# First mixture's results: two scattered rows per token instead of contiguous stores and gathers

### What does this kernel compute?

```python
x = x + _L0_gnn_ref(_layernorm(x), adj, ...)     # x: (64, 128, 128) float32
x = x + _L0_ffn_ref(_layernorm(x), gamma, beta, Wr, br, W1, b1, W2, b2)
x = x + _L1_gnn_ref(_layernorm(x), adj, adj, W_q, W_k, W_v, W_e, W_o)   # attention, 8 heads
x = x + _L1_ffn_ref(_layernorm(x), ...)          # attention with rotary embedding, then a second mixture

# _L0_ffn_ref, the first mixture: 8 experts, 2 per token
xn = (x - mu) * rsqrt(var + EPS) * gamma + beta
top_vals, top_idx = top_k(xn @ Wr + br, 2)
w = softmax(top_vals)
for e in range(8):
    h = gelu(xn @ W1[e] + b1[e])
    y = y + (h @ W2[e] + b2[e]) * w_full[..., e, None]
```

### Which lines change?

1. The graph layer writes each row's target, 2 x token + which expert, into the index column of `rows`.
2. In the first mixture SyncE fetches rows and weights with plain DMAs at an address read into a register (weights for every tile), and POOL scatters each tile's results with four indirect DMAs to `halves0`, two rows per token. A row buffer is fetched anew only when its tile's scatters have landed.
3. In the first attention SyncE loads the 512 KB of a group's two results per token into `pair`, and POOL adds them to x_sb in two additions. SyncE also refills `rows` with vacant rows, eight DMAs of 260 KB per group.
4. The plan of the first mixture no longer computes each token's slot among the tiles.

```diff
@@ graph layer, place
+                v.tensor_copy(row[:, par, :, :, D + 1].bitcast(I32), target[:, bass.ds(GB * r, GB), :])
-                v.tensor_copy(slot[:, bass.ds(GB * r, GB), :].rearrange("p b k -> p k b"), slot_now[:, :, :])
@@ first mixture, SyncE
-            for n in range(NTILE):
-                q.wait_ge(sg["yr"], n + 1)
-                q.dma_start(results[bass.ts(n, W), :].rearrange("(p b) d -> p (b d)", b=GB),
-                            yr[:, n % YR, :, :].rearrange("p b d -> p (b d)")).then_inc(put[n % YR], 16)
+            def fetch_rows(n):
+                if n >= XR:
+                    q.wait_ge(sg["yr"], n - XR + 1)
+                    q.wait_ge(put[(n - XR) % YR], 16 * GB * ((n - XR) // YR + 1))
+                at = q.value_load(x_at[0:1, n:n + 1], min_val=0, max_val=NROW // GB - 128)
+                q.dma_start(xr[:, n % XR, :], rows.rearrange("(a b) r -> a (b r)", b=GB)[bass.ds(at, 128), :]
+                            ).then_inc(xr_in[n % XR], 16)
+
+            def fetch_weights(n):
+                if n >= WR:
+                    q.wait_ge(sg["yt"], n - WR + 1)
+                at = q.value_load(w_at[0:1, n:n + 1], min_val=0, max_val=(E - 1) * 128)
+                q.dma_start(f(wt[:, n % WR, :]), w_dram[bass.ds(at, 128), :]).then_inc(wt_in[n % WR], 16)
...
+            for n in range(WR, NTILE):
+                fetch_weights(n)
+                if n + XR - WR < NTILE:
+                    fetch_rows(n + XR - WR)
@@ first mixture, POOL: its fetches go
+            def store(n):
+
+                p.wait_ge(sg["yr"], n + 1)
+                for b in range(GB):
+                    at = xr[:, n % XR, b * ROW + D + 1:b * ROW + D + 2].bitcast(U32)
+                    p.indirect_dma_start(halves, bass.IndirectOffsetOnAxis(ap=at, axis=0), yr[:, n % YR, b, :], None,
+                                         bounds_check=2 * B * N - 1, oob_is_err=False).then_inc(put[n % YR], 16)
@@ first attention, SyncE
+            def refill(g):
+
+                if has(g - 1):
+                    s.wait_ge(sg["refilled"], g * 16 * E)
+                for e in range(E):
+                    s.dma_start(vacant(e, g), c["vacant"][16 * e:16 * e + 16, :].unsqueeze(1).to_broadcast([16, W // (16 * GB), FILL])
+                                ).then_inc(sg["refilled"], 16)
+
+            def pairs(g, par):
+
+                if has(g - 2):
+                    s.wait_ge(sg["gained"], g - 1)
+                s.dma_start(pair[:, par, :, :, :].rearrange("p b k d -> p b (k d)"),
+                            io["halves0"][bass.ds(GB * N * 2 * g, GB * N * 2), :].rearrange("(b p k) d -> p b (k d)", b=GB, k=2)
+                            ).then_inc(pair_in[par], 16)
...
             def step(g, par):
+                if not rope and has(g + 2):
+                    pairs(g + 2, par)
                 if has(g + 1):
                     if not rope:
                         s.wait_ge(sg["input"], rise(g, 15, 16))
                     load(g + 1, 1 - par)
+                if not rope:
+                    refill(g)
+                if has(g + 1):
                     blocks(g + 1, 1 - par)
 
+            if not rope:
+                pairs(0, 0)
+                pairs(1, 1)
             load(0, 0)
             blocks(0, 0)
@@ first attention, POOL
-            def gain(g, k):
+            def gain(g):
 
                 par = g % 2
-                if k == 1:
-                    p.wait_ge(first[par], 16 * GB * (g // 2 + 1))
-                for b in range(GB):
-                    at = (GB * g + b) * 2 + k
-                    p.indirect_dma_start(x_sb[:, GB * g + b, :], None, io["results0"],
-                                         bass.IndirectOffsetOnAxis(ap=c["slot_at"][:, at:at + 1], axis=0),
-                                         compute_op=ALU.add).then_inc((first, both)[k][par], 16)
+                xg = x_sb[:, GB * g:GB * g + GB, :]
+                p.wait_ge(pair_in[par], 16 * (g // 2 + 1))
+                p.tensor_tensor(xg, xg, pair[:, par, :, 0, :], ALU.add).then_inc(sg["half"], 1)
+                p.wait_ge(sg["half"], g + 1)
+                p.tensor_tensor(xg, xg, pair[:, par, :, 1, :], ALU.add).then_inc(sg["gained"], 1)
...
-                        if g + 3 < NG and u == 2:
-                            gain(g + 3, 0)
-                        if g + 3 < NG and u == 5:
-                            gain(g + 3, 1)
+                        if g + 3 < NG and u == 7:
+                            gain(g + 3)
```

More of the change, by code:

```diff
@@ L200, in layer0_gnn @@
         dx, upd = sb("dx", [128, W]), sb("upd", [128, W])
-        seen, slot = c["seen"], c["slot"]
+        seen = c["seen"]
+        target = sb("target", [128, B, 2], I32)
         rows, w_dram = io["rows"], io["w_dram0"]
@@ L285, in _ @@
             step(0, 0)
-            for dst, src in ((w_route, io["w_route0"]), (b_route, io["b_route0"]), (gamma, io["gamma"]), (beta, io["beta"])):
-                q.dma_start(dst[:, :], src).then_inc(sg["r_small"], 16)
+            for dst, src in ((w_route, io["w_route0"]), (b_route, io["b_route0"]), (target, io["target"]), (gamma, io["gamma"]), (beta, io["beta"])):
+                q.dma_start(dst[tuple(slice(None) for _ in dst.shape)], src).then_inc(sg["r_small"], 16)
             step(1, 1)
@@ L345, in route @@
                 if not has(r - 1):
-                    t.wait_ge(sg["r_small"], 64)
+                    t.wait_ge(sg["r_small"], 80)
                 for b in range(GB):
@@ L611, in row_norm @@
                 if not has(r - 1):
-                    v.wait_ge(sg["r_small"], 64)
+                    v.wait_ge(sg["r_small"], 80)
                 v.wait_ge(sg["r_norm"], r + 1)
@@ L711, in step @@
                     layer_norm_stats(v, fronts, x_sb, g - 1, r_stats, r_mv)
-            v.memset(row[:, :, :, :, D + 1], VACANT)
             v.memset(seen[:, 0, :], 0.0).then_inc(sg["r_seen"], 1)
@@ L846, in layer0_ffn @@
         NU = KH * NTILE
-        w_dram, rows, results = io["w_dram0"], io["rows"], io["results0"]
-        plan, seen, slot, slot_at = c["plan"], c["seen"], c["slot"], c["slot_at"]
+        w_dram, rows, halves = io["w_dram0"], io["rows"], io["halves0"]
+        plan, seen = c["plan"], c["seen"]
         count, full, tiles, ends = sb("count", [128, E]), sb("full", [128, E, 16]), sb("tiles", [128, E]), sb("ends", [128, E])
@@ L852, in layer0_ffn @@
         owner, begin, expert = sb("owner", [128, NTILE]), sb("begin", [128, NTILE]), sb("expert", [128, NTILE])
-        kept = sb("kept", [128, NTILE])
         w_at, x_at = sb("w_at", [128, NTILE], U32), sb("x_at", [128, NTILE], U32)
-        jump, moved = sb("jump", [128, E]), sb("moved", [128, E - 1, B * 2])
         wt = sb("wt", [128, WR, BLOCK0], F32R)
@@ L861, in layer0_ffn @@
         yt, yr = sb("yt", [128, 2, W]), sb("yr", [128, YR, GB, D])
-        sg = {n: ctx.enter_context(nc.semaphore("f0_" + n)) for n in """counts plan w_at x_at jump moved slot_at
-            tile_xT xt_hi xt_lo h_out h h_hi h_lo y_out yt y_back yr put0 put1 put2""".split()}
+        sg = {n: ctx.enter_context(nc.semaphore("f0_" + n)) for n in """counts plan w_at x_at wt0 wt1 wt2 wt3 xr0 xr1 xr2 xr3 xr4 xr5 xr6 xr7
+            tile_xT xt_hi xt_lo h_out h h_hi h_lo y_out yt y_back yr""".split()}
         ctx.push(clear_behind(nc, sg))
         block = ctx.enter_context(nc.Block())
-        wt_in, xr_in = [io["soft"][f"f0_wt{k}"] for k in range(WR)], [io["soft"][f"f0_xr{k}"] for k in range(XR)]
-        put = [sg[f"put{k}"] for k in range(YR)]
+        wt_in, xr_in = [sg[f"wt{k}"] for k in range(WR)], [sg[f"xr{k}"] for k in range(XR)]
+        put = [io["soft"][f"f0_put{k}"] for k in range(YR)]
         def column(n, k):
@@ L874, in _ @@
         def _(q):
-            for n in range(NTILE):
-                q.wait_ge(sg["yr"], n + 1)
-                q.dma_start(results[bass.ts(n, W), :].rearrange("(p b) d -> p (b d)", b=GB),
-                            yr[:, n % YR, :, :].rearrange("p b d -> p (b d)")).then_inc(put[n % YR], 16)
-            for r in range(YR):
-                q.wait_ge(put[r], 16 * len(range(r, NTILE, YR)))
+            def fetch_rows(n):
[10 more added lines that the diff above has]
+                q.dma_start(f(wt[:, n % WR, :]), w_dram[bass.ds(at, 128), :]).then_inc(wt_in[n % WR], 16)
+            q.wait_ge(sg["x_at"], 1)
+            fetch_rows(0)
+            q.wait_ge(sg["w_at"], 1)
+            for n in range(WR):
+                fetch_weights(n)
+                fetch_rows(n + 1)
+            for n in range(WR + 1, XR):
+                fetch_rows(n)
+            for n in range(WR, NTILE):
+                fetch_weights(n)
+                if n + XR - WR < NTILE:
+                    fetch_rows(n + XR - WR)
         @block.tensor
@@ L984, in weigh @@
                 if n >= YR:
-                    v.wait_ge(put[n % YR], 16 * (n // YR))
+                    v.wait_ge(put[n % YR], 16 * GB * (n // YR))
```

(50 more changed lines are left out.)

### What does the profiler show before the change?

How to read it: one execution, slowest core, us unless ns; L and a number is a source line. 1 busy time by engine, 2 the same in 40 slices (tenths; PEclk the granted TensorE clock), 3 DMA queues, 4 the chain that set the end, 5 groups by cost and what they waited for, 6 DMA issues and landing times. The chain is left out here.

```text
span 2135.4 us, 31233 instructions
## 1 busy us (share of the span) xinstructions
PE 1633.8 (77%) x9011; PEld 1343.8 (63%) x9011; DVE 1305.0 (61%) x3549; ACT 984.1 (46%) x2200; POOL 1103.8 (52%) x1095
## 2 busy tenths in 40 slices
PE   4999999996188833999999667676767638888880
PEld 3777777775166622888888556565666526676760
DVE  3666666666266634898898545554554437665664
ACT  2333233322066622777777455454545325555550
POOL 1154445444444448666661145656655546776761
PEclk9999999998599975999999778877787759999995
DMA  7865456540166622433332011111110135333337
GB/s 203 242 150 130 114 142 152 129 115 30 61 201 203 203 59 36 66 58 58 63 54 45 16 27 31 35 30 36 40 33 26 42 129 179 124 99 125 123 105 237
DMA packets 140750, 210.83 MB, mean 99 GB/s; under 512 B 24342, under 2 KB 83482, under 8 KB 137574
## 3 DMA queue, kind: packets, MB, share of 16 engines
q1 hardware_dynamic: 91414, 110.92, 20.1%
q0 software_dynamic: 49088, 97.56, 16.4%
q10 hardware_dynamic: 144, 1.11, 0.2%
HBM read 126.62 MB, written 91.53 MB: 102 GB/s over the span
## 5 line engine op out<-in xcount | busy, mean ns | idle before, releaser
L1895 POOL DMA_INDIRECT x_sb<-results,slot_at x128 | 198.7, 1552 | 63.8 <-issue 31.1
L787 POOL DMA_INDIRECT rows<-g_row,g_slot_i x128 | 128.6, 1005 | 182.4 <-DVE g_slot_i L660 146.4
L1523 ACT ACTIVATE a_probs<-a_scores,a_top 128x128 f32<-128x128 f32 x512 | 163.7, 392 | 90.1 <-DVE a_top L1738 88.4
L2227 POOL DMA_INDIRECT halves<-f_yr,f_xr x156 | 162.7, 1043 | 80.7 <-issue 42.2
L1328 PEld LDWEIGHTS a_bank<-a_v_ones,a_probsT 128*128 128x128 f32 x1536 | 190.7, 195 | 0.1
L1328 PE MATMUL a_bank<-a_v_ones,a_probsT 128*128 128x17 f32 (+1 forms) x1536 | 188.9, 260 | 0.0
L1531 ACT ACTIVATE a_probsT<-a_bank 128x512 f32<-128x512 f32 x192 | 112.4, 586 | 153.3 <-PE a_bank L1314 152.7
L1733 DVE SCALAR_TENSOR_TENSOR a_scores<-a_adj,a_w_edge,a_bank 128x128 f32<-128x128 f32 x512 | 143.0, 341 | 50.3 <-PE a_bank L118 31.9
L116 PE MATMUL f_bank<-f_xt_hi,f_wt 128*128 128x512 f32 x312 | 135.4, 434 | 46.0 <-DMA f_wt<-w_dram,f_w_at 45.6
L1857 POOL DMA_INDIRECT rows<-a_row,a_slot_i x128 | 124.6, 973 | 38.2 <-issue 38.2
L2135 DVE TENSOR_TENSOR f_work<-f_work,f_bank 128x512 f32<-128x512 f32 x117 | 80.5, 688 | 97.1 <-PE f_bank L118 97.1
(11 more groups left out here) (367 smaller groups left out, 4778.2 us busy)
## 6 DMA issues: line engine op xcount, KB each, us to landing
rows<-vacant SPq DMA_DIRECT2D x128, 260.0 KB
results<-f_yr SPq DMA_DIRECT2D x39, 256.0 KB, 2.1
w_dram<-g_split SPq DMA_DIRECT2D x32, 288.0 KB, 2.5
a_k_blocks<-a_k_split SPq DMA_DIRECT2D x128, 64.0 KB
a_k_blocks<-a_k_split SPq DMA_DIRECT2D x64, 128.0 KB
f_work<-halves SPq DMA_DIRECT2D x16, 512.0 KB, 5.0
g_raw<-in_w SPq DMA_DIRECT2D x16, 288.0 KB, 3.6
w_dram<-g_split SPq DMA_DIRECT2D x8, 513.5 KB, 4.3
```

The costliest lines, as they stand in the source:

```text
L787: p.indirect_dma_start(rows, bass.IndirectOffsetOnAxis(ap=slot_i[:, par, k, b:b + 1], axis=0), row[:, par, b, k, :], None).then_inc(sent[p ...
L1523: i = a.activation(probs[:, u % 2, bass.ts(h, N)], src[:, bass.ts(h, N)], ACT.Exp, bias=top[:, u % 2, h:h + 1])
L1895: p.indirect_dma_start(x_sb[:, GB * g + b, :], None, io["results0"], bass.IndirectOffsetOnAxis(ap=c["slot_at"][:, at:at + 1], axis=0), com ...
L2227: p.indirect_dma_start(halves, bass.IndirectOffsetOnAxis(ap=tile_row(n, b, D + 1, D + 2).bitcast(U32), axis=0), yr[:, n % YR, b, :], None, ...
```

### How long did it take before?

| what | value |
|---|---|
| time, median of 3 runs | 2132.85 us |
| time of the profiled execution | 2137.23 us, span 2135.4 us |
| granted TensorE clock, mean | 0.868 of full |
| PE, DVE, ACT, POOL busy | 1633.8, 1305.0, 984.1, 1103.8 us |
| gathers with add in the first attention (L1895, POOL) | 128, 1552 ns each, 198.7 us |
| scatters of the second mixture (L2227, POOL) | 156, 1043 ns each, landing 2.3 us after issue |
| contiguous stores of the first mixture | 39 of 256 KB, landing after 2.1 us |
| loads of the second mixture's results | 16 of 512 KB, landing after 5.0 us |
| refilling `rows` with vacant rows (graph layer) | 128 of 260 KB |
| first result tile of the first mixture (DVE L987) | starts at 596.99 us |

### Did it help?

Change in run time: +4.3%.

The changed kernel takes 2226.85 us (median of 4 runs, 2222.3 to 2229.95) against 2133.57 us before (4 runs): a ratio of 1.0432, 95% interval 1.0408 to 1.0455, 93 us slower. The profiled executions have spans of 2220.4 and 2135.4 us, 85.0 us apart; the stages are compared by these.

A forecast was written before the change was run, and what follows sets the result against it. The prediction took POOL's scatters, at 5.3 to 5.45 us per tile, to bound the first mixture, and TensorE the attention's steady part. It summed 2133 + 33 - 27 = 2139 us, range 2124 to 2162.

The forecast's parts named there:

- +33 us in the first mixture: First mixture: the last scatter must land before the attention, whose start moves from 778.5 to about 812 us.
- -27 us at the start of the attention: Attention's start: -19 us before the first transpose and -8 us at the third group's wait, as gathers become loads.
- POOL becomes the slowest engine, at 5.3 to 5.45 us per tile: First mixture: four scatters per tile replace two fetches on POOL; 39 tiles end near 808 us.
- SyncE's fetches, which now wait on landed scatters, can add to it: First mixture: fetches held back by scatters could delay the attention's start beyond +33 us; no size given.
- -19 was forecast: Attention's start: first transpose about 13 us in instead of 32, with a 512 KB load and two adds replacing gathers.
- -8 was forecast: Attention's third group: TensorE's 13.8 us wait for eight gathers shrinks to some 6 with a load and two adds.
- Twelve gathers stand before the first transpose: Attention's start, kernel before: this many gathers were taken to precede the transpose, 32 us after the first gather.
- in its steady part that buys nothing: Attention's steady part: removing gathers gains nothing, as TensorE is already busy 117.5 of 120 us at full clock.
- I count nothing: Attention: refilling vacant rows adds 33 MB, 2 MB per 22 us group; with DMA busy 0.36, no cost.
- the forecast sum: Whole kernel: 2133 + 33 - 27 = 2139 us.

### Why was the prediction wrong?

The forecast was 2139 us, from +33 us in the first mixture and -27 us at the start of the attention, with a range of 2124 to 2162. Measured: 2227 us.

The main cause of the outcome is a ring of waits in the first mixture that is three tiles long. The stage, from its count of rows to the attention's first load, takes 299.8 us instead of 204.6, +95 us; the attention takes back 29 us at its start and loses 21 us in its steady part. SyncE fetches rows and weights from one in-order queue, and each row fetch now waits until an earlier tile's scatters have landed. The weights behind it wait too, TensorE waits for the weights, and the next scatters wait for TensorE. One turn takes 21 us in the trace and carries three tiles: 7.0 us each, where a tile took 4.9 us before. With nothing changed but the place of the row fetches in SyncE's order (two tiles later, a ring of five tiles) the kernel took 2167.6 us instead of 2226.9; with seven row buffers instead of eight, a ring of two tiles, it took 2336.2 us (one run). So the ring is worth 59 us of the 93.

Point by point:

- "POOL becomes the slowest engine, at 5.3 to 5.45 us per tile", and so +33 us. As a bound this was right, but it was not what bound: the changed kernel needs 6.88 us per tile, with POOL busy 156 of 281 us. With the row fetches two tiles later POOL scatters without a pause at 5.36 us per tile, and the stage grows from 204.6 to 240.2 us, +36.
- **The step that failed**: "SyncE's fetches, which now wait on landed scatters, can add to it", a clause with no number. It was worth some 60 us of the stage's 95, and the upper end of the range, 2162, left 23 us above the forecast. The ring looks five tiles long by the buffers (four weight buffers, and one tile more in the order), while VectorE weighs a tile's results only two tiles later, which leaves three. Its terms in the changed kernel's trace: 4.6 us from the issue of the weights to TensorE's start, 5.2 us more to the weighing, about 1.5 us to POOL, 5.1 us of scatters, 3.5 us until SyncE issues the row fetch that waited for them, 1.1 us to the next weights, 21.0 us in all. Most of them could be read before the change: weights landed after 4.5 us, from TensorE's first product with them (657.70) to VectorE's next weighing (663.98) it was 6.3 us, and in the second mixture 1.5 us from the weighing to the first scatter, 3.9 us to the start of the fourth (2069.82 to 2073.72) and 2.3 us to its landing. That is an estimate of 18.5 us, or 6.2 us per tile in a ring of three, already above POOL's 5.45.
- The added weight traffic (weights for every tile, also where the buffer still holds them) had no term in the sum. Leaving it out cost nothing: the kernel before with weights fetched for all 39 tiles takes 0.9999 of its time.
- The attention's start, -27 us: from the attention's first load to the first scores it is 37.6 us instead of 66.3, -28.7. That this came so close is partly luck, as two misses cancel. The first transpose comes 15.7 us after that load instead of 32.5, -17 where -19 was forecast; the wait at the second projection is 3.6 us instead of 13.8, -10 where -8 was forecast. "Twelve gathers stand before the first transpose" was misread: twelve stand before the statistics, but sixteen stood in POOL's order ahead of the scaling (778.50 to 807.80 us).
- The removed gathers, "in its steady part that buys nothing", and for the refill of the vacant rows "I count nothing". The refill costs nothing: with it in place, DMA's share at 0.73 and the load of the results issued earlier the scores took 349.6 us, 351.1 before. But the steady part did cost 20.9 us, for another reason: SyncE issues the load of a group's results behind eight block copies, it lands too late, and POOL's additions then delay the subtraction that TensorE needs: its wait for it is 1.3 us per group (13.4 us in 10) instead of 0.2 (2.4 us in 11). With that one load moved ahead of the copies and the refill the whole kernel took 2205.1 us instead of 2226.9. So this term was mis-sized at 0.
- The clock was not forecast. The same 776 matmuls kept TensorE busy 181 us instead of 155, at a mean granted clock of 0.85 instead of 0.98 of the full 2.4 GHz. Behind a wait of 4.59 us for weights (start at 792.47) the granted clock was 0.56 over the next 3.9 us, most of it the level of 1.2 GHz, and the large products took 0.63 us instead of 0.39; then it was 1.00 again. It came with the ring's waits: with the row fetches two tiles later the mean over the stage is 0.92. How much of a turn of the ring is due to the lower clock, no run separates.

With both orders changed (row fetches two tiles later, the load of the results ahead of the copies and the refill) the kernel takes 2141 us, 1.0046 of the time before (1.0028 to 1.0064): 10 us more, where the forecast sum had 6. That is what the sum had described, POOL's scatters against the shorter start. The idea was priced about right; the order of the queue that carries it had no number in the sum.

The landing of a scatter is a term that recurs in the ring. The Trainium skill, DMA: Bandwidth & Descriptors, section Anatomy of one DMA — SWDGE (gpsimd) path, says of a DMA's fixed part of about 2 us that it "is dominated by **completion latency**, not setup latency", and gives 2.0 us plus the bytes over 436,000 per us; for the 64 KB of a scatter that is an estimate of 2.15 us. The trace is near this in the second mixture of the kernel before (median 2.3 us, DMA share 0.39) and above it in the changed first mixture (median 2.7 us at 0.44, and 3.1 us between 640 and 780 us). The Trainium skill, DMA: Bandwidth & Descriptors, section Two DMAs through the same engine are not ordered, says that the issuing engine should wait on the first DMA's semaphore before it issues the dependent one. The wait for the scatters in SyncE's queue is such a wait, as the row fetch overwrites the indices that the scatters read; no run here tries it without.

### What carries over to other kernels?

When a wait is added to an in-order queue, follow the queue past it: list what is issued behind the wait, who needs that, and whether the wait's own releaser hangs on it. If it does, add up one turn of the ring and divide by the tiles that are in it, counted from the lag of each engine's order and not from the number of buffers; compare that with the busiest engine's time per tile. The remedy needed no buffer here: issue first what is needed soonest, and let the transfer with the late wait stand as late as its use permits.

### What did the runs show of the hardware?

- SyncE's fetch at a register's address is cheap: 0.33 us of issue, and 1.10 us from a row fetch to the weights behind it with the register read between. Its weights landed 4.5 us after issue at a DMA share of 0.44 (4.7 us at 0.57, with the row fetches two tiles later), as those that POOL fetched indirectly did before (4.5 us at 0.58).
- POOL's indirect scatters start every 1.29 us for as long as they are fed (0.98 us and a gap of 0.30 us; 1.34 us on average over a stage of 156, as some take longer), while its gathers with add took 1.55 us and 0.30 us.
- Eight refill DMAs of 260 KB occupy SyncE's queue for 11 us (10.97 us at 1053.21 of the changed kernel's timeline), and with the load of the results issued early a DMA share of 0.73 in the attention left TensorE at 118.2 of 120 us.
